# Four nodes side by side in a tile: the last block of a spline-convolution graph net in 16 tiles instead of 32

## The edit

Before, the four nodes of a tile are 32 apart (node = block*128 + quarter*32 + tile); after, they are neighbours (node = block*128 + tile*4 + quarter). The 53 nodes of the lone block then lie in its first 14 tiles, and it is given `LT` = 16 tiles; `BASE` falls from 800 to 784. The 352 padding edges go to 11 absent nodes, 32 to each, where they went to 75. The evacuations write their tiles in the new order. The lone block gathers 16 tiles in `conv` and stores 16; its four later units run on zeros set once. In `last_conv` its third and fourth unit are left out. `t_row` is filled from a new DRAM tensor `t_quad`, which holds `t` sorted by quarter and is stored by four DMAs after `t` is done.

```diff
-SPREAD = NT * P - N
-BASE = NT * TPB
+LT = -(-(N % P) // (2 * NQ * 8)) * 16
+BASE = (NT - 1) * TPB + LT
+SPREAD = LT * NQ - N % P
...
             def base_slots():
-                t = ch.did(nc.vector.tensor_scalar(tmp_i[:, :], src_i[:, :], TPB - 1, None, ALU.bitwise_and))
+                t = ch.did(nc.vector.tensor_scalar(tmp_i[:, :], src_i[:, :], 2, TPB - 1, ALU.arith_shift_right, ALU.bitwise_and))
...
-                t = ch.did(nc.vector.tensor_scalar(tmp_i[:, :], src_i[:, :], 5, NQ - 1, ALU.arith_shift_right, ALU.bitwise_and))
+                t = ch.did(nc.vector.tensor_scalar(tmp_i[:, :], src_i[:, :], NQ - 1, None, ALU.bitwise_and))
...
(conv)
+                self.parts = LT * PARTS // TPB if lone else PARTS
+            def came(self, p):
+                return (self.seen - (self.second and p >= LT * PARTS // TPB)) * (16 * TPB // PARTS)
...
-                if i % UP == 0:
-                    dve.wait_ge(came[h.feat][i // UP], h.seen * (16 * TPB // PARTS))
+                if i % UP == 0 and i // UP < h.parts:
+                    dve.wait_ge(came[h.feat][i // UP], h.came(i // UP))
...
+            ch.need(ch.did(nc.vector.memset(feat[:, 1, LT:, :], 0.0)))
             first(LONE)
...
-                nc.scalar.copy(agg[:, :, h.second, :].rearrange("p f (q t) -> p f q t", q=NQ)[:, :, :, i * UT:(i + 1) * UT],
-                               agg_ps[:K, (i if h.second else POS["u", i]) % 2, :].rearrange("p (t q f) -> p f q t", t=UT, q=NQ)).then_inc(agg_copied, 1)
+                nc.scalar.copy(agg[:, :, h.second, i * UT * NQ:(i + 1) * UT * NQ],
+                               agg_ps[:K, (i if h.second else POS["u", i]) % 2, :].rearrange("p (n f) -> p f n", f=F)).then_inc(agg_copied, 1)
...
             def part(h, p):
+                if p >= h.parts:
+                    return
                 for j in range(p * TPB // PARTS, (p + 1) * TPB // PARTS):
...
(last_conv)
-    LONE = [("u", 0), ("u", 1), ("r", 0), ("u", 2), ("r", 1), ("u", 3), ("r", 2), ("r", 3)]
+    LONE = [("u", 0), ("u", 1), ("r", 0), ("r", 1), ("r", 2), ("r", 3)]
+    NL = LT // UT
...
+        t_quad = nc.dram_tensor("t_quad", (NQ, NT * TPB * D), F32, kind="Internal").ap()
...
+            for q in range(NQ):
+                sp.dma_start(t_quad[q, :].rearrange("(b j d) -> j b d", j=TPB, d=D),
+                             t_sb[q:P:NQ, :, :]).then_inc(m_quad, 16)
             sp.wait_ge(m_stored, 16 * NG)
+            sp.wait_ge(m_quad, 16 * NQ)
             for q in range(NQ):
-                sp.dma_start(t_row[q * Q:(q + 1) * Q, 0:BASE, :].rearrange("p (b j) d -> p b (j d)", j=Q),
-                             t_nodes.rearrange("(b q j) d -> q b (j d)", q=NQ, j=Q)[q:q + 1].to_broadcast([Q, NT, Q * D])).then_inc(t_row_in, 16)
+                sp.dma_start(t_row[q * Q:(q + 1) * Q, 0:BASE, :].rearrange("p t d -> p (t d)"),
+                             t_quad[q:q + 1, 0:BASE * D].to_broadcast([Q, BASE * D])).then_inc(t_row_in, 16)
...
-            for i in range(NU):
+            for i in range(NL):
                 unit(PAIRS, i)
...
-            base(PAIRS, 2)
-            base(PAIRS, 3)
             sum_up(PAIRS + 1)
```

More of the change, by code:

```diff
@@ L36 @@
 ST = BASE + ROUNDS * OT
-assert E <= EP * ET and (EP * ET - E) // SPREAD < Q and ROUNDS % 2 == 0 and PAIRS < ROUNDS
+assert E <= EP * ET and EP * ET - E == Q * SPREAD and ROUNDS % 2 == 0 and PAIRS < ROUNDS
 W = 7
@@ L228, in _ @@
         def _(sp):
-            sp.wait_ge(padded, 2)
+            sp.wait_ge(padded, 1)
             for to, of in split(src, src_i, 1):
                 sp.dma_start(to, of).then_inc(src_in, 16)
-            sp.wait_ge(padded, 4)
+            sp.wait_ge(padded, 3)
             for to, of in split(dst, dst_i, 1):
@@ L251, in _ @@
             tail = src_i[:, REST:ET]
-            whole = (ET - REST) // SPREAD
-            pool.iota(tail[:, 0:whole * SPREAD], [[0, whole], [1, SPREAD]], base=N, channel_multiplier=0).then_inc(padded, 1)
-            pool.iota(tail[:, whole * SPREAD:], [[1, ET - REST - whole * SPREAD]], base=N, channel_multiplier=0).then_inc(padded, 1)
+            pool.iota(tail, [[0, Q], [1, SPREAD]], base=N, channel_multiplier=0).then_inc(padded, 1)
             nc.gpsimd.memset(dst_i[:, REST:ET], 0).then_inc(padded, 1)
@@ L1051, in take_sums @@
                     got = sum_ps[k, v, 0:P // CG * KS]
[L1052 to L1055, removed]
+                    place = to[k, u].rearrange("p k (t g q) -> p t q k g", g=CG, q=many)[:, :, :, :, q]
                     last = nc.scalar.copy(place, got.rearrange("p (t q k) -> p t q k", q=many, k=KS))
@@ L1432, in take_x @@
                     hold(act, x_free, h.turn + 1, held["act"])
-                act.wait_ge(came[h.feat][part], h.seen * (16 * TPB // PARTS))
+                act.wait_ge(came[h.feat][part], h.came(part))
                 taken = nc.scalar.copy(x_part[:, ts, :], feat[:, h.feat, ts, FH:HX])
-                if part == PARTS - 1:
+                if part == h.parts - 1:
                     taken.then_inc(x_ready, 1)
@@ L1687, in store @@
                 hold(sp, x_ready, h.turn + 2, held["sp"])
-                sp.dma_start(x_slots[:, bass.ds(h.block * (TPB * FIN), TPB * FIN)],
-                             x_part[:, :, :].rearrange("p t f -> p (t f)")).then_inc(x_stored, 16)
+                n = h.parts * (TPB // PARTS)
+                sp.dma_start(x_slots[:, bass.ds(h.block * (TPB * FIN), n * FIN)],
+                             x_part[:, 0:n, :].rearrange("p t f -> p (t f)")).then_inc(x_stored, 16)
                 hold(sp, x_stored, h.turn * 16 + 16, held["sp"])
@@ L1789, in last_conv @@
         x_clear, x_back = sem("x_clear"), sem("x_back")
+        m_quad = sem("m_quad")
+        t_quad = nc.dram_tensor("t_quad", (NQ, NT * TPB * D), F32, kind="Internal").ap()
         t_index = sb("t_index", [P, PAIRS + 1, GATHERED + OT], I32, c)
@@ L2228, in take @@
                 u, ts = i // NU, slice(i % NU * UT, (i % NU + 1) * UT)
-                nc.scalar.copy(agg[:, :, u, :].rearrange("p f (q t) -> p f q t", q=NQ)[:, :, :, ts],
-                               agg_ps[:K, at % 2, :].rearrange("p (t q f) -> p f q t", t=UT, q=NQ)).then_inc(agg_copied, 1)
+                nc.scalar.copy(agg[:, :, u, ts.start * NQ:ts.stop * NQ],
+                               agg_ps[:K, at % 2, :].rearrange("p (n f) -> p f n", f=F)).then_inc(agg_copied, 1)
             def take_o(n, i, at):
```

## What the kernel has to compute

```python
def spline_conv(x, row, col, basis, idx, W, b):
    z = jnp.einsum('ni,kio->nko', x, W).reshape(N * K, Fout)
    gathered = z[col[:, None] * K + idx]
    msg = jnp.einsum('es,eso->eo', basis, gathered)
    out = jax.ops.segment_sum(msg, row, num_segments=N)
    deg = jax.ops.segment_sum(jnp.ones_like(msg[:, 0]), row, num_segments=N)
    return out / jnp.maximum(deg, 1.0)[:, None] + b
...
h = jnp.ones((N, 1), x.dtype)
h = jax.nn.elu(spline_conv(h, row, col, basis, idx, stn1_w, stn1_b))
h = jax.nn.elu(spline_conv(h, row, col, basis, idx, stn2_w, stn2_b))
h = jax.nn.elu(h @ stn3_w + stn3_b)
t = h @ stn4_w + stn4_b
new_pseudo = jnp.clip(pseudo + t[col] - t[row], 0.0, 1.0)
basis2, idx2 = spline_basis(new_pseudo)
return spline_conv(x, row, col, basis2, idx2, conv_w, conv_b)
...
x = _layernorm(x + _L0_gnn_ref(x, edge_index, edge_attr_3, ...), axis=-1)
```

## Where the time went without the edit

| | before |
|---|---|
| median of 3 runs | 2998.2 us |
| profiled execution | 3003.78 us, span 3002.0 us |
| mean granted TensorE clock | 0.777 of full speed |
| busy: TensorE, its weight loads | 2061.8, 1701.3 us |
| busy: VectorE, ScalarE, GpSimd | 1872.9, 1185.7, 2063.1 us |
| placing and first convolution | up to 1251 us |
| second convolution | 1251 to 2437 us |
| third convolution and norm | 2437 to 3002 us |

### One profiled run, no edit

The page is one execution under the profiler, slowest core; times in us unless marked ns, Lnnn a source line. Parts: engine busy times, 40 slices in busy tenths (PEclk is TensorE's granted clock), DMA queues, the critical chain, the costliest instruction groups (busy, mean ns, idle before and its releaser), DMA issues. The chain is left out here.

```text
span 3002.0 us, 71831 instructions
## 1 busy us (share of the span) xinstructions
PE 2061.8 (69%) x24833; PEld 1701.3 (57%) x24833; DVE 1872.9 (62%) x5327; ACT 1185.7 (39%) x1896; POOL 2063.1 (69%) x2099
## 2 busy tenths in 40 slices
PE   4666555555555037378787777777778877999997
PEld 4566555444555024256565566565566656888885
DVE  8888777667775138454544455445455448888885
ACT  3444333333343044232333322333223336666664
POOL 1777777777777753377777777777777727888872
PEclk7555555555555559789999999899998969999998
DMA  2000000000000020132222222222222213222221
GB/s 104 4 3 3 3 3 3 3 3 3 3 3 3 3 52 2 49 49 55 55 50 56 47 56 55 49 56 47 56 55 49 57 28 47 32 32 33 32 32 22
DMA packets 217166, 97.18 MB, mean 32 GB/s; under 512 B 194238, under 2 KB 197668, under 8 KB 216736
## 3 DMA queue, kind: packets, MB, share of 16 engines
q0 software_dynamic: 63904, 47.85, 9.5%
q1 hardware_dynamic: 152824, 44.10, 6.4%
q10 hardware_dynamic: 260, 2.56, 0.2%
HBM read 69.77 MB, written 24.97 MB: 32 GB/s over the span
## 5 line engine op out<-in xcount | busy, mean ns | idle before, releaser
L275 POOL DMA_INDIRECT slots<-record,slot_i x784 | 759.7, 969 | 305.5 <-issue 246.3
L1633 POOL DMA_INDIRECT feattwo<-table,index x800 | 757.8, 947 | 258.9 <-issue 239.1
L1523 PE MATMUL agg_pstwo<-aparttwo,basistwo 128*125 128x256 f32 x1600 | 442.6, 438 | 224.8 <-DVE aparttwo L1352 134.6
L1523 PEld LDWEIGHTS agg_pstwo<-aparttwo,basistwo 128*125 128x125 f32 x1600 | 341.5, 220 | 322.0 <-issue 258.1
L535 PE MATMUL lookup<-places,hot_t 128*128 128x75 f32 x1568 | 343.0, 407 | 109.4 <-ACT hot_t L601 109.4
L1352 DVE TENSOR_TENSOR aparttwo<-feattwo,factorstwo 128x1024 f32<-128x1024 f32 x200 | 243.4, 1217 | 266.0 <-DMA feattwo<-table,index 265.8
L535 PEld LDWEIGHTS lookup<-places,hot_t 128*128 128x128 f32 x1568 | 325.2, 314 | 131.6 <-issue 131.6
L1441 ACT COPY aggtwo<-agg_pstwo 125x1024 f32<-125x1024 f32 x200 | 202.4, 1012 | 489.3 <-PE agg_pstwo L1523 489.3
L1541 PE MATMUL rows_pstwo<-aggtwo,wttwo 125*64 125x64 f32 x9728 | 294.3, 222 | 53.3 <-ACT aggtwo L1447 18.6
L1541 PEld LDWEIGHTS rows_pstwo<-aggtwo,wttwo 125*64 125x64 f32 x9728 | 288.8, 138 | 70.4 <-issue 70.4
L526 PE MATMUL row_bc<-ident_h,col_labels 128*128 128x128 f16 x791 | 103.4, 307 | 260.7 <-ACT col_labels L574 260.6
(11 more groups left out here) (327 smaller groups left out, 3731.9 us busy)
## 6 DMA issues: line engine op xcount, KB each, us to landing
feattwo<-table,index POOLq DMA_INDIRECT x800, 2.5
x_slots<-x_part SPq DMA_DIRECT2D x25, 512.0 KB
apart<-x_slots SPq DMA_DIRECT2D x400, 32.0 KB
slots<-record,slot_i POOLq DMA_INDIRECT x784, 2.1
slots<-zeros SPq DMA_DIRECT2D x1, 5544.0 KB, 21.8
apart_o<-x_slots SPq DMA_DIRECT2D x208, 8.0 KB
extra<-t_nodes,t_index POOLq DMA_INDIRECT x192
rec<-slots SPq DMA_DIRECT2D x12, 224.0 KB, 2.5
```

The source lines that it names most:

```text
L275: pool.indirect_dma_start(slots, bass.IndirectOffsetOnAxis(ap=slot_i[:, u, j:j + 1], axis=0), record[:, u, j, :], None).then_inc(sent[u], 16)
L1523: last = nc.tensor.matmul(agg_ps[:K, at, j * NQ * F:(j + 1) * NQ * F], basis[:, i % 2, j, :], apart[:, i % 2, j].rearrange("p q f -> p (q ...
L1633: pool.indirect_dma_start(feat[:, h.feat, j, :], None, table, bass.IndirectOffsetOnAxis(ap=index[:, h.feat, j:j + 1], axis=0)).then_inc(ca ...
```

## Timing with the edit

Run time stayed within half a per cent, down by 0.49%.

| | before | after |
|---|---|---|
| median | 3000.08 us (5 runs) | 2986.38 us (2983.82 to 2987.82, 5 runs) |
| ratio, with 95% interval | | 0.9951 (0.9937 to 0.9966) |
| profiled execution | 3003.78 us, span 3002.0 us | 2983.82 us, span 2982.1 us |
| mean granted TensorE clock | 0.777 | 0.783 |
| busy: GpSimd, TensorE | 2063.1, 2061.8 us | 2046.9, 2059.8 us |

The kernel became 13.7 us faster by the medians, where 23.8 us were forecast; 2986.4 us is 1.4 us above the forecast range. The two spans differ by 19.9 us, more than the medians, because the profiled execution before was one of the longer ones (five runs took 2997.2 to 3005.3 us) and the one after was the shortest.

The account below looks back on a forecast made before the run. The prediction took GpSimd's gather queue to bound the second convolution and TensorE the end of the third: 2998.2 - 20.0 (gathers) - 3.8 (two units) = 2974.4 us, range 2968 to 2985.

Parts of the forecast that it names:

- a gather off GpSimd's queue is worth its 1.25 us: Second convolution: GpSimd's back-to-back gathers set the stage's end; lone block's fall from 32 to 16, saving 20.0 us.
- TensorE has the room to follow: Second convolution: TensorE, busy some three quarters of the loop, can follow queues running 20 us ahead.
- a loss of 5 to 8 us to a held buffer: Second convolution: smaller miss if TensorE fell behind early in the loop and held GpSimd's buffer; no separate chance given.
- the store should fit into that: Ahead of the broadcast into t_row: the added store sorted by quarter fits the free time, with no term in the sum.
- The slack of 20 us: Between the t_row broadcast's issue at 2476.6 and first use at 2496.4 us: 20 us less its landing are free.
- the loss that the forecast had named: At t_row: a sorted store of some 45 us costs about 30 us net, total 3004 us; slower given 0.03.
- the end of the third convolution: Lone block, TensorE without a gap: two units of 2.01 and 1.98 us go, 3.8 us counted.
- the shorter records and the new order cost nothing else on the path: Shorter records and reordered evacuations: no change on the path, as element counts are the same.

## Looking back

### Why the kernel gained 13.7 us and not the forecast 23.8 us

**The cause of the shortfall** is the store that the new order of nodes needs. The values t must be sorted by quarter for the fill of t_row, and four DMAs write them to DRAM in 3,200 pieces of 12 bytes. Without these DMAs the changed kernel had a ratio of 0.9925 (0.9909 to 0.9942) to the kernel before instead of 0.9951 (0.9937 to 0.9966), 7.8 us less. Added alone to the kernel before, they made it 7.2 us slower (ratio 1.0024, 1.0014 to 1.0033). A second and smaller part is a wait of 4.2 us of GpSimd for a buffer. With both out the ratio was 0.9911 (0.9894 to 0.9927, 26.7 us faster), and the forecast 23.8 us lies inside that interval.

**Right: a gather off GpSimd's queue is worth its 1.25 us.** The forecast took 16 x 1.25 = 20.0 us from the lone block's gathers. GpSimd fetches the features of the second convolution with one gather for each tile, and its queue sets the pace of that stage. With the gathers put back and all else left, the gathers took 15.5 us longer in the trace and the kernel 18.3 us. The 15.5 us are the 20.0 us less the 4.2 us wait, which only the kernel with fewer gathers has.

**Wrong in part: "TensorE has the room to follow".** The forecast let GpSimd's queue run 20 us ahead of where it had been and named a loss of 5 to 8 us to a held buffer only as a less likely case. GpSimd did run into such a buffer once, right after the lone block. The edges past a node's 32nd place lie in tiles of pieces, and the gathered features of the pieces of all rounds go into one buffer, which is free when ScalarE has copied the features out of it, and ScalarE does that behind TensorE's eighth piece. GpSimd came some 21 us sooner and the copy only 8.6 us; TensorE still ran all eight units of the lone block ahead of it, four of them on zeros. A slack of 9.3 us became a wait of 4.2 us. With a buffer of their own for the lone block's pieces, the gathers took 1140.0 us from the first to the last, as forecast, instead of 1143.8 us. The kernel's time fell by 2.4 us by the ratios with this buffer added to the changed kernel, and by 4.2 us with it added to the kernel without the store; both are inside the intervals, so the times don't show this part, only the traces do. In the first of these traces TensorE's last two units of the stage took 6.25 us at a granted clock of 0.61 instead of 3.69 us at 1.00 and gave 2.6 us back.

That these units took only 3.69 us in the trace of the changed kernel was luck: in the kernel before they took 6.44 us, and the forecast hadn't counted on a gain there. It hid most of the wait, so that the second convolution gave 18.8 of the 20.0 us in the profiled execution, though the gathers gave only 16.0 us.

The Trainium skill, "TensorE: Matmul & The Clock Gate", in its Part 1 on the HAM clock gate, says that a hardware monitor halves the clock of the array according to how busy it has been. The traces agree in that the same sixteen matmuls ran at either level, after TensorE had stood idle. They don't show which idle time decides: TensorE was idle for 5.83 us ahead of the 6.25 us and for 3.65 us ahead of the 3.69 us, but for 3.31 us ahead of the 6.44 us of the kernel before.

**Wrong: "the store should fit into that" slack.** This is the step that failed and cost most: the sum had no term for the store, and it cost 7 to 8 us. The slack of 20 us was real and was enough: t_row, the broadcast of t that needs the sorted copy, was filled from 2466.8 us on, and VectorE took its first use at 2480.2 us right behind its own previous step. So the loss that the forecast had named, 30 us if the store took some 45 us and VectorE had to wait for t_row, wasn't the one that came: the fill could start 13.8 us after the first issue of the store. The step asked only whether the result of the store would be late, and gave the store no price for the engines that work beside it. In that stretch TensorE, ScalarE and VectorE pass eight groups of tiles from one to the next, with little slack. Their own steps took no longer with the store (VectorE's masking 782 to 783 ns, ScalarE's step for `hot` 1148 to 1149 ns, with it and without it), but some of them started late. VectorE's idle times there grew, by about 1.5 us each for two groups in the changed kernel and about 3 us each with the 16 gathers put back. TensorE, idle meanwhile, then fell to the clock of 0.50, and two groups whose matmuls had taken 1.02 us took 1.68 us. From the last write of t to the first use of t_row the traces with the store show 27.8, 29.0, 29.0, 29.5 and 33.1 us, those without it 22.9, 23.1 and 23.4 us.

The nearest row of the kernel before had pointed the other way: seven stores of t to the DRAM tensor t_nodes, together also 3,200 pieces of 12 bytes, landed in 3.2 us each (the median). No run leaves them out, so what they cost isn't known. The sorted store took 13.8 us from its first issue to the start of the fill that waits for it.

The Trainium skill, "DMA: Bandwidth & Descriptors", in its Specifications, states that below 512 bytes a transfer loses the line rate and is done by read-modify-write. The trace agrees as to the rate: 38.4 KB took 13.8 us. That they are done by read-modify-write no run here shows. The stores to t_nodes have pieces of the same size and landed sooner, so the size of the pieces alone doesn't set the time.

**Right: the end of the third convolution.** The forecast took 3.8 us for two units of the lone block that are left out. From the last pair's block to the lone block it took 20.1 us before and 16.0 us after, 4.1 us less.

**Right: the shorter records and the new order cost nothing else on the path.** From the first use of t_row to the last pair it took 465.4 and 466.3 us, and the 39.6 us ahead of the last write of t were the same. The first gather came 1.8 us earlier in the profiled execution, no more than such traces differ among themselves (1249.8 to 1252.9 us).

**Open.** Why the store slows the engines isn't settled. VectorE and ScalarE started 1.3 to 3.4 us after the modelled end of the TensorE work that they needed, and the profile names "remote" or that work as the releaser. Whether TensorE's work, its signal or their own next instructions came late can't be told from these records. It isn't the later fill of t_row: with the store added alone to the kernel before, that fill began at 2486.5 us, behind the four late starts from 2481.8 to 2486.1 us. Nor does the load on the DMA engines alone explain it. In the 14 us behind the last write of t their main queue took 75.9% of their time in the kernel before, with the fill of t_row, and 26.9% after the change, with the store (packets, MB, share of 16 engines), and only the second came with late starts:

```profile
q1 hardware_dynamic: 5012, 1.36, 75.9%
```

```profile
q1 hardware_dynamic: 3687, 0.04, 26.9%
```

Handing over the same pieces in seven portions changed nothing (ratio 0.9953), but the last portions still went beside the groups, so it shows only that smaller portions don't help. A store of fewer and longer pieces wasn't tried, nor one that is over before the groups begin.

### What to carry to other kernels

A transfer whose result is early can still cost time: price it by what runs beside it while it is on its way, above all where engines hand small steps to each other, and allow for an idle TensorE to return at the slower clock. When work is taken off the engine that sets the pace, look for the next buffer that it will ask for, and at which engine's speed that buffer is freed; a slack that is shorter than the time saved becomes a wait. Price a new layout by the conversions it needs as well as by what it saves: here the conversion took back about a third of what the layout saved (7 to 8 of 24 us).

### What the runs showed of the hardware

- Four DMAs of 800 pieces of 12 bytes each made a stretch of 23 us of TensorE, ScalarE and VectorE beside them longer by 4.4 to 10 us, though no step of it waits for them. The single steps took no longer (VectorE's masking 782 to 783 ns in all traces); they started later. DMA engines that were busy for 75.9% with the fill of t_row caused no such late starts in the kernel before.
- Sixteen matmuls of the second convolution took 3.69 us at a granted clock of 1.00 and 6.25 us at 0.61. Time saved ahead of such a place can be lost to the slower clock (2.6 of 3.8 us here). The idle time just before didn't decide it: it was 3.65 us ahead of the 3.69 us, and 3.31 us ahead of the 6.44 us that they took in the kernel before.
- The stretch of the eight groups varied by over 5 us between traces with the store, and by 0.5 us between traces without it. A single trace of a disturbed stretch is a poor price: 4.4 us were read, 7 to 8 us were timed.
